# Two buffers for the SwiGLU segments of a fused attention and FP4 feed-forward kernel

## What was changed

In the second stage the segments alternate between two buffers for h (fB and a new hB), two for its sign (u3) and two for the quantized values (xhq). To make room, qfr goes from three slots to two, xam from two to one, and the staging tile wpstage is replaced by half of qv. With qfr at two slots and the load for tile j + 2 still recorded at the head of tile j, ahead of tile j's reads of the same slot, tile j reads the q features of tile j + 2 (only the last two tiles read their own). The transposes get an option, off by default, to use psT in two halves; with it off the name psT0 stands for psT throughout. The weight preparation in the first stage calls transpose_group in place of the same loop written out.

```diff
         def transpose_group(src_ap_fn, nchunks, dst_t, dst_buf, loc_fuse=None,
                             evac="V", dst_off=0, src_bufs=()):
             rsrc = list(src_bufs)
-            for j in range(0, nchunks, KC):
-                m = min(KC, nchunks - j)
+            step = 4 if os.environ.get("KTS", "0") == "1" else KC
+            for j in range(0, nchunks, step):
+                m = min(step, nchunks - j)
+                hf = (j // 4) % 2 if step == 4 else 0
+                pb = f"psT{hf}"
...
-        qfr = sb("qfr", [P, 3, KC, P], BF16)
+        qfr = sb("qfr", [P, 2, KC, P], BF16)
...
-        xam = sb("xam", [P, 2, KC, P], BF16)
+        xam = sb("xam", [P, KC, P], BF16)
...
-        xhq = sb("xhq", [P, 768], BF16)
-        u3 = sb("u3", [P, 768], BF16)
+        xhq = sb("xhq", [P, 2, 768], BF16)
+        u3 = sb("u3", [P, 2, 768], BF16)
+        hB = sb("hB", [P, 768], F32)
...
-        wpstage = sb("wpstage", [P, 512], F32)
...
-                    dma(wpstage[:], wpT_d[c * P:(c + 1) * P, h * 512:(h + 1) * 512],
-                        ["wpstage"], ["wpstage"], sem="DX", eng="A", cost=2000)
+                    dma(qv[:, 0:512], wpT_d[c * P:(c + 1) * P, h * 512:(h + 1) * 512],
+                        ["qv0"], ["qv0"], sem="DX", eng="A", cost=2000)
...
-            dma(qfr[:, r3, :, :].rearrange("p c q -> p (c q)"), qfm_d[j],
-                ["qfm_dram", f"qfr{r3}"], [f"qfr{r3}"], sem="DQ", eng="S", cost=2500)
+            r2q = j % 2
+            dma(qfr[:, r2q, :, :].rearrange("p c q -> p (c q)"), qfm_d[j],
+                ["qfm_dram", f"qfr{r2q}"], [f"qfr{r2q}"], sem="DQ", eng="S", cost=2500)
...
+                    hv, hb = (fB, "fB") if s % 2 == 0 else (hB, "hB")
+                    u3v = u3[:, s % 2, :]
+                    u3b = f"u3{s % 2}"
...
-                        ("V", (lambda e, b_=b0, w_=bw, p_=pu: e.scalar_tensor_tensor(
-                            fB[:, b_:b_ + w_], fA[:, 0:w_], 0.5, p_[:, 0:w_],
-                            ALU.mult, ALU.mult)), ["fA", nu, "fB"], ["fB"]),
-                        ("A", (lambda e, b_=b0, w_=bw: e.activation(
-                            u3[:, b_:b_ + w_], fB[:, b_:b_ + w_], AF.Sign)),
-                         ["fB", "u3"], ["u3"]),
+                        ("V", (lambda e, b_=b0, w_=bw, p_=pu, h_=hv: e.scalar_tensor_tensor(
+                            h_[:, b_:b_ + w_], fA[:, 0:w_], 0.5, p_[:, 0:w_],
+                            ALU.mult, ALU.mult)), ["fA", nu, hb], [hb]),
+                        ("A", (lambda e, b_=b0, w_=bw, h_=hv, u_=u3v: e.activation(
+                            u_[:, b_:b_ + w_], h_[:, b_:b_ + w_], AF.Sign)),
+                         [hb, u3b], [u3b]),
...
             def qnt_list(s):
                 s0, sw = SEGS[s]
-                return quant_ops(fB[:, 0:sw], "fB", xhq[:, 0:sw], ("hqA", "hqB"),
-                                 sw, 0, sgn_pre=(u3[:, 0:sw], "u3"), force_wide=True,
-                                 g_off=True)
+                hv, hb = (fB, "fB") if s % 2 == 0 else (hB, "hB")
+                return quant_ops(hv[:, 0:sw], hb, xhq[:, s % 2, 0:sw],
+                                 (f"hqA{s % 2}", f"hqB{s % 2}"),
+                                 sw, 0, sgn_pre=(u3[:, s % 2, 0:sw], f"u3{s % 2}"),
+                                 force_wide=True, g_off=True)
```

More of the change, by code:

```diff
@@ L436, in transpose_group @@
             rsrc = list(src_bufs)
-            for j in range(0, nchunks, KC):
-                m = min(KC, nchunks - j)
+            step = 4 if os.environ.get("KTS", "0") == "1" else KC
[3 more added lines that the diff above has]
+                pb = f"psT{hf}"
                 for c in range(m):
-                    E("T", lambda e, jj=j + c, cc=c: e.transpose(
+                    E("T", lambda e, jj=j + c, cc=4 * hf + c: e.transpose(
@@ L441, in transpose_group @@
                         psT[:, cc, :], src_ap_fn(jj), ident_b[:]),
-                      reads=rsrc + ["ident", "psT"], writes=["psT"])
+                      reads=rsrc + ["ident", pb], writes=[pb])
                 if loc_fuse is None:
                     if evac == "A":
-                        E("A", lambda e, jj=j + dst_off, mm=m: e.activation(
+                        E("A", lambda e, jj=j + dst_off, mm=m, h_=hf: e.activation(
                             dst_t[:, jj:jj + mm, :].rearrange("p c q -> p (c q)"),
-                            psT[:, 0:mm, :].rearrange("p c q -> p (c q)"), AF.Copy),
-                          reads=["psT", dst_buf], writes=[dst_buf], cost=230 + m * P)
+                            psT[:, 4 * h_:4 * h_ + mm, :].rearrange("p c q -> p (c q)"),
+                            AF.Copy),
+                          reads=[pb, dst_buf], writes=[dst_buf], cost=230 + m * P)
@@ L449, in transpose_group @@
                     else:
-                        E("V", lambda e, jj=j + dst_off, mm=m: e.tensor_copy(
+                        E("V", lambda e, jj=j + dst_off, mm=m, h_=hf: e.tensor_copy(
                             dst_t[:, jj:jj + mm, :].rearrange("p c q -> p (c q)"),
-                            psT[:, 0:mm, :].rearrange("p c q -> p (c q)")),
-                          reads=["psT"], writes=[dst_buf], cost=160 + m * P)
+                            psT[:, 4 * h_:4 * h_ + mm, :].rearrange("p c q -> p (c q)")),
+                          reads=[pb], writes=[dst_buf], cost=160 + m * P)
@@ L454, in transpose_group @@
                 else:
                     loc_t, loc_buf = loc_fuse
-                    E("V", lambda e, jj=j, mm=m: e.scalar_tensor_tensor(
+                    E("V", lambda e, jj=j, mm=m, h_=hf: e.scalar_tensor_tensor(
                         dst_t[:, jj:jj + mm, :].rearrange("p c q -> p (c q)"),
-                        psT[:, 0:mm, :].rearrange("p c q -> p (c q)"), 1.0,
+                        psT[:, 4 * h_:4 * h_ + mm, :].rearrange("p c q -> p (c q)"), 1.0,
                         loc_t[:, jj:jj + mm, :].rearrange("p c q -> p (c q)"),
@@ L460, in transpose_group @@
                         ALU.mult, ALU.add),
-                      reads=["psT", loc_buf], writes=[dst_buf], cost=160 + m * P)
+                      reads=[pb, loc_buf], writes=[dst_buf], cost=160 + m * P)
         E("G", lambda e: e.memset(ident_b[:], 0.0), writes=["ident"])
@@ L541, in prep_task @@
                     m = min(KC, sw // P - j)
[L542 to L549, removed]
+                    transpose_group(
+                        lambda jj, p_=pr, b_=j: wqchunk[:, p_, (b_ + jj) * P:(b_ + jj + 1) * P],
+                        m, wstg_out[:, pr], f"wstg{pr}", evac="A",
+                        src_bufs=(f"wqcA{pr}", f"wqcB{pr}"))
                     dma(dst_v[:, g0 + j:g0 + j + m, c * P:(c + 1) * P],
@@ L785, in p2_reloads @@
                 for h in range(2):
-                    dma(wpstage[:], wpT_d[c * P:(c + 1) * P, h * 512:(h + 1) * 512],
-                        ["wpstage"], ["wpstage"], sem="DX", eng="A", cost=2000)
+                    dma(qv[:, 0:512], wpT_d[c * P:(c + 1) * P, h * 512:(h + 1) * 512],
+                        ["qv0"], ["qv0"], sem="DX", eng="A", cost=2000)
                     E("A", lambda e, cc=c, h_=h: e.activation(
-                        wB[:, cc, h_ * 512:(h_ + 1) * 512], wpstage[:], AF.Copy),
-                      reads=["wpstage", "wB"], writes=["wB"], cost=700)
+                        wB[:, cc, h_ * 512:(h_ + 1) * 512], qv[:, 0:512], AF.Copy),
+                      reads=["qv0", "wB"], writes=["wB"], cost=700)
         def p2_prefetch(j):
@@ L813, in p2_tile @@
             xqb = f"xqr{r3}"
-            qfv = qfr[:, r3, :, :]
-            qfb = f"qfr{r3}"
+            qfv = qfr[:, sp, :, :]
+            qfb = f"qfr{sp}"
             locv = loc[:, sp, :, :]
             locb = f"loc{sp}"
-            xamv = xam[:, sp, :, :]
-            xamb = f"xam{sp}"
+            xamv = xam[:, :, :]
+            xamb = "xam"
             gv = g_sb[:, sp, :]
@@ L911, in tdown @@
                 nch = sw // P
-                transpose_group(lambda jj: xhq[:, jj * P:(jj + 1) * P], nch,
-                                hqloc[:, :, :], "hqloc", evac="A",
-                                src_bufs=("hqA", "hqB"))
+                sp2 = s % 2
+                hql = hqloc
+                hqb = "hqloc"
+                transpose_group(lambda jj, s_=sp2: xhq[:, s_, jj * P:(jj + 1) * P], nch,
+                                hql, hqb, evac="A",
+                                src_bufs=(f"hqA{sp2}", f"hqB{sp2}"))
                 for lc in range(nch):
@@ L917, in tdown @@
                     for half in range(2):
-                        E("T", lambda e, l_=lc, g_=gk, h_=half: e.matmul(
-                            psDown[:, h_ * 512:(h_ + 1) * 512], hqloc[:, l_, :],
+                        E("T", lambda e, l_=lc, g_=gk, h_=half, q_=hql: e.matmul(
+                            psDown[:, h_ * 512:(h_ + 1) * 512], q_[:, l_, :],
                             wdT_q[:, g_, h_ * 512:(h_ + 1) * 512],
```

(2 more changed lines are left out.)

## The computation

```python
xn = layernorm(x)
q, k = elu(xn @ Wq.T) + 1, elu(xn @ Wk.T) + 1        # 16 heads of 64
v = xn @ Wv.T
attn = (q @ (k.T @ v)) / max(q . sum(k), 1e-6)       # linear attention over the sequence
local = conv3(xn, conv_w) + conv_b                   # 3 taps along the sequence
s = (attn + local) @ Wp.T + bp
gate, up = fp4(xn) @ fp4(w_gate).T, fp4(xn) @ fp4(w_up).T      # 1024 -> 2816
h = silu(gate) * up
g = silu(fp4(h) @ fp4(w_down).T)                     # 2816 -> 1024
out = x + s * g
# fp4: blocks of 16; scale = max|x| / 6; each value to {0, .5, 1, 1.5, 2, 3, 4, 6} * scale
```

## The kernel as it stood

| | |
|---|---|
| time, median of 2 runs | 3790.55 us |
| the profiled execution's own time | 3794.76 us |
| its span, slowest core (core 1) | 3793.2 us |
| spans of the eight cores | 3748.8 to 3793.2 us |
| busy share of the span: TensorE, VectorE, ScalarE, GpSimd | 58%, 56%, 31%, 46% |
| TensorE busy in 500 us of the second stage, 2700 to 3200 | 342.36 us |
| VectorE, ScalarE, GpSimd busy there | 268.58, 110.68, 225.22 us |
| granted TensorE clock there (1 is full) | 0.84 |

### Profiler output for the unedited kernel

How to read it: one execution, slowest core, us unless ns; L and a number is a source line. 1 busy time by engine, 2 the same in 40 slices (tenths; PEclk the granted TensorE clock), 3 DMA queues, 4 the chain that set the end, 5 groups by cost and what they waited for, 6 DMA issues and landing times.

```text
span 3793.2 us, 39390 instructions; the slowest of 8 cores (3748.8 to 3793.2 us)
## 1 busy us (share of the span) xinstructions
PE 2199.3 (58%) x10384; PEld 1034.4 (27%) x10384; DVE 2141.5 (56%) x4035; ACT 1172.3 (31%) x1726; POOL 1744.7 (46%) x1431
## 2 busy tenths in 40 slices
PE   1444444444453554147778777776766767676676
PEld 0222222222221222023333333332333323332332
DVE  3766576667666767035555554554545555455554
ACT  1643454355435543012222122221222222222221
POOL 1555455545554555134444444444444444444443
PEclk9655555565565666567777777787888888888887
DMA  5211222122112211710010001001010010100100
GB/s 164 78 56 64 67 71 66 53 75 72 56 58 70 71 54 52 237 42 26 26 34 23 28 28 31 28 23 34 25 32 27 23 37 20 34 26 26 34 12 23
DMA packets 71740, 190.25 MB, mean 50 GB/s; under 512 B 9345, under 2 KB 16305, under 8 KB 71522
## 3 DMA queue, kind: packets, MB, share of 16 engines
q1 hardware_dynamic: 38418, 83.66, 7.1%
q0 software_dynamic: 16976, 57.95, 4.8%
q10 hardware_dynamic: 16128, 46.14, 4.2%
HBM read 127.95 MB, written 59.77 MB: 49 GB/s over the span
## 4 chain that ended last, share of the span: by engine, by line
PE 35%; DVE 19%; issue 17%; POOL 13%; ACT 8%; DMA 7%; DVEq 1%; POOLq 0%; ACTq 0%; SPq 0%
PE psG L878 7%; PE psDown L918 7%; PE psG L883 6%; PE psV L664 4%; POOL xhq L394 3%; DVE bscale L358 3%; PE psDown L971 2%; DVE u2am L375 2%; PE psK L664 2%; DMA wpstage<-wpT 2%; PE psV L680 2%; PE psT L440 2%; POOL qv L366 2%; DVE u2am L378 2%; ACT hqloc L445 2%
## 5 line engine op out<-in xcount | busy, mean ns | idle before, releaser
L878 PE MATMUL psG<-wgT_q,xqr 128*128 128x512 bf16 (+1 forms) x1792 | 569.1, 384 | 104.9 <-DVE fB L894 83.4
L883 PE MATMUL psG<-wuT_q,xqr 128*128 128x512 bf16 (+1 forms) x1792 | 532.3, 376 | 75.8 <-DVE fA L891 74.2
L366 POOL TENSOR_TENSOR qv<-qv,brs 128x512 f32<-128x512 f32 (+2 forms) x264 | 316.8, 1207 | 447.4 <-DVE brs L364 421.9
L918 PE MATMUL psDown<-wdT_q,hqloc 128*128 128x512 bf16 x1408 | 422.1, 455 | 69.4 <-ACT hqloc L445 69.2
L391 POOL TENSOR_TENSOR u2am<-u2am,u 128x768 bf16<-128x768 bf16 (+1 forms) x128 | 193.8, 1514 | 469.4 <-DVE u2am L378 469.4
L888 ACT ACTIVATE fA<-psG 128x512 f32<-128x512 f32 (+1 forms) x224 | 113.0, 505 | 759.5 <-POOL loc L863 400.5
L543 PE MATMUL psT<-ident_b,wqchunk 128*128 128x128 bf16 x528 | 67.1, 306 | 412.1 <-POOL wqchunk L394 382.1
L386 POOL TENSOR_TENSOR u2am<-u2am,wqchunk 128x512 bf16<-128x512 bf16 (+1 forms) x136 | 166.1, 1244 | 233.5 <-DVE u2am L378 228.7
L878 PEld LDWEIGHTS psG<-wgT_q,xqr 128*128 128x128 bf16 x1792 | 189.7, 109 | 292.3 <-issue 233.9
L371 DVE TENSOR_SCALAR u2am<-qv 128x512 bf16<-128x512 f32 (+2 forms) x264 | 158.5, 601 | 176.7 <-POOL qv L366 175.6
L883 PEld LDWEIGHTS psG<-wuT_q,xqr 128*128 128x128 bf16 x1792 | 186.8, 109 | 249.6 <-issue 171.0
(11 more groups left out here) (142 smaller groups left out, 4512.8 us busy)
## 6 DMA issues: line engine op xcount, KB each, us to landing
x_sb<-x ACTq DMA_DIRECT2D x32, 512.0 KB, 3.7
qv<-x ACTq DMA_DIRECT2D x32, 512.0 KB, 3.6
out<-qv SPq DMA_DIRECT2D x64, 256.0 KB, 2.0
wstage<-wg SPq DMA_DIRECT2D x22, 512.0 KB
wstage<-wu SPq DMA_DIRECT2D x22, 512.0 KB
xnfm_d<-xnfm_s POOLq DMA_DIRECT2D x32, 256.0 KB, 2.3
qfm_d<-qfm_s POOLq DMA_DIRECT2D x32, 256.0 KB, 2.5
xqfm_d<-xqfm_s POOLq DMA_DIRECT2D x32, 256.0 KB, 2.7
```

The costliest lines, as they stand in the source:

```text
L366: lambda e: e.tensor_tensor(qvp.rearrange("p (b k) -> p b k", k=16), qvp.rearrange("p (b k) -> p b k", k=16), rs_b, ALU.mult), qb + [rb], qb),
L878: e.matmul(p_[:, 0:w_], xqv[:, k_, :], wgT_q[:, k_, a_:a_ + w_], start=(k_ == 0), stop=(k_ == KC - 1))),
L883: e.matmul(p_[:, 0:w_], xqv[:, k_, :], wuT_q[:, k_, a_:a_ + w_], start=(k_ == 0), stop=(k_ == KC - 1))),
L918: E("T", lambda e, l_=lc, g_=gk, h_=half: e.matmul(psDown[:, h_ * 512:(h_ + 1) * 512], hqloc[:, l_, :], wdT_q[:, g_, h_ * 512:(h_ + 1) * 512],
```

## Measured

The kernel needs nearly the same time, 0.44% more.

The changed kernel takes 3781.13 us (median of 43 runs), the kernel before 3766.81 us over 42 runs, of which the two told of ahead lie at the upper end (3758.08 to 3792.37 us); the ratio is 1.0044, 95% interval 1.0028 to 1.006. That is 0.0044 x 3766.81 = 17 us more, where 26 us less had been forecast.

A forecast was written before the change was run, and what follows sets the result against it. Two serial chains, the four segments' quantization through shared bscale and the fA wait, were taken to bound the second stage, not TensorE; 0.8 us won in each of 32 tiles, 26 us, gave 3765 us, range 3710 to 3835 us.

The forecast's parts named there:

- a cost that was put at nothing: Second stage, two-slot qfr: tile j reads what the load for tile j+2 just wrote; issued long before attention, counted 0 us.
- the 26 us of gain: Second stage: 0.8 us counted of a likely 1.5 us per tile, over 32 tiles.
- bscale, qv, u2am and fA, which stay single, hold the chain: Second stage: these buffers stay single, so early products h don't shorten the quantization chain; DVE waited 140.8 us for bscale.
- The 0.8 us per tile that were to be won: Second stage: the part counted of a likely 1.5 us per tile from L894 and L835.
- Both gains that were named: Second stage: 0.68 us of L894 inside the chain, once or twice a tile, and up to 1.0 us at L835.
- The product of h: L894 on VectorE stands inside the quantization chain; 0.68 us could be won, once or twice a tile.
- the 1.0 named as its most: Next tile's convolution step L835 finds fB free earlier, segment 3 being in hB: up to 1.0 us, 23.0 us over 23 waits.
- The risk named: List scheduler puts early L891/L894 halves into the quantization chain: 0.68 us in four segments of 32 tiles, 87 us, giving 3878 us.
- the gap of under 0.2 us: After L378 ended at 3015.0, the POOL pair and then the reduction follow with gaps this small, so early h doesn't help.

## Looking back

### Why the prediction was wrong

The forecast was a slightly faster kernel, 3765 us with 26 us gained; it came out 0.44% slower, about 17 us. Two steps failed: a cost that was put at nothing was about 15 us (the ratio of 1.0044 against 1.0005 with that cost alone removed), and the 26 us of gain did not come.

**Main cause.** The changed kernel is slower because TensorE waits for a load of q features that comes too late. The step of the prediction that failed was the one on the two-slot qfr: tile j now reads the q features that the load recorded in tile j has just written, "that load is issued long before the attention part, so I count nothing". In most tiles this is so (one load was issued at 1913.81 us and first read at 1939.57). In the first tile of each batch of four it is not. There the load stands in the SP queue behind the output stores of the tile before and behind the xqr load (issued at 1881.21 and then 1884.11 us in the tile looked at), while the matmuls for the denominators stand early in the tile and waited until 1886.82. The kernel before issued its load at the same point of the tile, for a read two tiles later. TensorE stood seven times for 40.7 us in all. Each time VectorE's reciprocal of the denominators stood in front of the first segment's product, which began 1.9 to 5.1 us after its input was ready, 18.7 us in seven tiles. The stretches into these tiles, from the last quantization step of the tile before to the first of the new tile, grew from 271.4 to 290.4 us, which is 19.0 of the 19.8 us that this core lost over its tiles. Two runs show the cause: the two q slots with the load at the head of the tile, put alone into the kernel before, took 3778.15 us, ratio 1.0042; the changed kernel with that load moved behind the reads took 3764.98 us, ratio 1.0005, against 1.0044 as it was.

The Trainium skill, "DMA: Bandwidth & Descriptors", section "Rules for kernel authors", advises to issue a DMA early and wait for its semaphore late. The trace agrees: with two tiles between load and read the 2.6 us of the transfer (median) were hidden, with none they were part of TensorE's wait.

**That bscale, qv, u2am and fA, which stay single, hold the chain.** Borne out for bscale, the buffer of the block scales: with h, its sign and the quantized values doubled, the reduction that writes bscale waited 171.6 us for the last read of it in the segment before, where it had been 137.2, and without the late load the time equals that of the kernel before. No run doubled qv, u2am or fA, so their part is not shown.

**The 0.8 us per tile that were to be won.** Nothing came: from the first segment's last quantization step to the last segment's, a tile took 31.69 us before and 31.80 us with the doubled buffers and the load moved (means of 32 tiles). Both gains that were named are there in the rows. The product of h has left its place in front of the middle step's end; but it had cost about 0.4 us there and not its own 0.68, as the step with it took 11.04 us and the one without it 10.63. The convolution step has left the last segment, which won 1.15 us in the tile looked at, more than the 1.0 named as its most. What failed is that each was counted as gone, and the list scheduler had only put it elsewhere. The convolution step went in front of GpSimd's scaling in the segment before, as it waits for the reduction that frees fB, and cost 1.02 us. The early products went in front of VectorE's steps in the segment before that and cost 0.35 us (0.50 on average). The risk named, early products between the links of the chain, did occur, but in one segment of the tile looked at and at half the price.

**What the forecast left out.** It took the gap of under 0.2 us between the last read of bscale and the next reduction as proof that bscale alone bounds, and so the h buffers as idle. Two edges were nearly tied: one through bscale, the other through the sign buffer, where the second half of h waits for the Sign and the Sign for GpSimd to be done with the old sign (L391). With the first one taken away the reduction began only 0.38 us earlier. Doubling the block scales alone gave 47 us, h, sign and quantized values alone nothing, and both together 197 us. So the buffers that the change doubled were half of a good change. (A tile of the second stage took 67.0 us, and not 65.)

**What stays open.** With the late load moved, the seven stretches into the first tile of a batch were still 5.0 us longer than before, and the other stretches between tiles 8.2 us shorter; what shifts there was not looked into. The single xam and the weight staging in qv were not run by themselves; the run that contains both without the q wait has a ratio of 1.0005 (0.9986 to 1.0025), so they and the h buffers could each be worth a few us that cancel.

### What to carry to other kernels

When a ring buffer loses a slot, follow the load that fills it: see which tile it is for, who reads the slot next in recorded order, and when the in-order queue really issues it in the worst tile, not in the usual one. When two edges end within a few tenths of a microsecond of each other, removing one shows little (here nothing or 47 us, against 197 for both); list every single buffer that the next iteration's chain needs, and double them together. And in a list-scheduled kernel an operation taken off a chain is put somewhere else: look for what it now stands in front of.

### What had not been expected of the hardware

In the tile looked at, a wait of 5.1 us on TensorE held up the first segment's product by 1.9 us, and it did so through an engine that had nothing to do with the load: VectorE's queue is in order, and the reciprocal of the denominators stood ahead of the product whose input was ready at 1885.97 us. What was won and lost here lies in what stands in front of what in the queues of the engines.
